# Depthwise convolution in four quarters of the matrix array, and a DRAM scratch filled in pieces inside the loop

### What is the reference?

```python
v = ALPHA * v + shortcut
attn = softmax(q @ k.T * HD ** -0.5)
x_spa = attn @ v
c3, c5, c7 = dwconv(xc, conv3_w), dwconv(xc, conv5_w), dwconv(xc, conv7_w)   # xc: v as (windows, C, 7, 7)
x_spa = 0.25 * (x_spa + c3 + c5 + c7)
xw = BETA * x_spa + v
xo = windows_back(xw)
y = silu(xo @ ffn_in_w.T) @ ffn_out_w.T
x = layernorm(THETA * y + xo)
t = x + tanh(layernorm(x) @ W_ih.T + b_ih + b_hh)      # first steps of a scan, h0 = 0
...
t = t + mixture_of_experts(layernorm(t))               # 8 experts, top 2
```

### What was edited?

- The convolution's matmuls now use all four 64x64 quarters of the array. `v_all` holds channels 32 to 63 on the other half of the partitions than before, so those channels' matmuls read one half and write the other. There are 4 groups of 16 channels (32 matmuls), each group fills two banks (one for channels 0 to 31, one for 32 to 63), and four banks are used in all instead of two. The number and the shape of the matmuls stay.
- The result lies in the bank as (window, channel) with 8 channels side by side, where it was (channel, window); so a matmul writes every eighth element, and VectorE's 8 adds go through bank and `xo` in runs of 8 elements, where they went through `xo` with a step of 64.
- Each swap is 8 DMAs of 32 KB where it was 4 of 64 KB.
- The pad rows are no longer written at the start by ScalarE's queue (14 DMAs of 2176 KB, with GpSimd waiting for all of them). SyncE writes the first 32 blocks behind the first swap, and 12 blocks in each iteration behind the swap of chunk 7; GpSimd waits for them ahead of an iteration's scatters.

```diff
-PAD_REPEAT = 16
-PAD_LOADS = NBLOCKS * BLOCK // (128 * PAD_ROWS * PAD_REPEAT)
+PAD_STEP = 12
+PAD_FIRST = NBLOCKS - ITERS * PAD_STEP
...
-    v_swapped = [sem(f"v_swapped{k}", 2 * CHUNKS, 16) for k in range(2)]
+    v_swapped = [sem(f"v_swapped{k}", 4 * CHUNKS, 16) for k in range(2)]
...
             for j in range(2):
                 for s in range(2):
-                    to, fro = slice(64 * s, 64 * s + 64), slice(64 * j, 64 * j + 64)
-                    sp.dma_start(v_all[to, row:row + 8, :].rearrange("p (q j) k -> p q j k", j=2)[:, :, j, :],
-                                 v_tok[fro, c % 2, :, s, :]).then_inc(v_swapped[c % 2].h, 16)
+                    fro = slice(64 * j, 64 * j + 64)
+                    for side in range(2):
+                        to, ch = slice(64 * (s ^ side), 64 * (s ^ side) + 64), slice(HCH * side, HCH * side + HCH)
+                        sp.dma_start(v_all[to, row:row + 8, ch].rearrange("p (q j) k -> p q j k", j=2)[:, :, j, :],
+                                     v_tok[fro, c % 2, :, s, ch]).then_inc(v_swapped[c % 2].h, 16)
...
+        def store_pads(dst, blocks):
+
+            sp.dma_start(dst.rearrange("(p r f) c -> p r (f c)", p=128, f=PAD_ROWS),
+                         pad[:].rearrange("p f c -> p (f c)").unsqueeze(1)
+                         .broadcast_to([128, blocks, PAD_ROWS * RW])).then_inc(pad_stored.h, 16)
+
+        later = rows_dram[PAD_FIRST * BLOCK:].rearrange("(n p) c -> n p c", p=PAD_STEP * BLOCK)
+
         def iteration(i, following):
...
                 swap_values(i, c)
+            store_pads(later[bass.ds(i, 1)].rearrange("a p c -> (a p) c"), PAD_STEP)
             swap_values(i, CHUNKS)

         swap_values(0, 0)
+        sp.wait_ge(pad_made.h, PRIME + 2)
+        store_pads(rows_dram[0:PAD_FIRST * BLOCK], PAD_FIRST)
...
             pool.wait_ge(vh_done.h, vh_done.upto(i, CHUNKS))
+            pool.wait_ge(pad_stored.h, pad_stored.upto(i, 1))
             scatter(i, 0, LATE // 2)
...
-        pool.wait_ge(pad_stored.h, PRIME + 16 * PAD_LOADS)
...
-        act.wait_ge(x_loaded.h, x_loaded.upto(0, 8 * GROUP))
-        act.wait_ge(pad_made.h, PRIME + 2)
-        pad_v = rows_dram.rearrange("(n p r f) c -> n p r (f c)", p=128, r=PAD_REPEAT, f=PAD_ROWS)
-        for n in range(PAD_LOADS):
-            act.dma_start(pad_v[n], pad[:].rearrange("p f c -> p (f c)").unsqueeze(1)
-                          .broadcast_to([128, PAD_REPEAT, PAD_ROWS * RW])).then_inc(pad_stored.h, 16)
...
             for n in range(8):
-                dve.wait_ge(conv_mm.h, conv_mm.upto(i, n + 1))
-                part = xo[:, :, 8 * n:8 * n + 8].rearrange("p n k -> p k n")
-                nc.vector.tensor_tensor(part, bank(n % 2).rearrange("p (k n) -> p k n", n=PAIRS), part, ALU.add
-                                        ).then_inc(conv_done.h, 1)
+                dve.wait_ge(conv_mm.h, conv_mm.upto(i, n // 2 + 1))
+                lo = HCH * (n % 2) + 8 * (n // 2)
+                nc.vector.tensor_tensor(xo[:, :, lo:lo + 8], bank(n % 4).rearrange("p (n k) -> p n k", k=8),
+                                        xo[:, :, lo:lo + 8], ALU.add).then_inc(conv_done.h, 1)
...
-            for n in range(8):
+            pe.wait_ge(sub_done.h, sub_done.upto(i, UNITS))
+            for n in range(4):
                 if n >= 2:
-                    pe.wait_ge(conv_done.h, conv_done.upto(i, n - 1))
+                    pe.wait_ge(conv_done.h, conv_done.upto(i, 2 * (n - 1)))

                 pe.sem_inc(passed.h, 1)

                 for k in range(8):
-                    for s in range(2):
-                        last = mm(bank(n % 2)[64 * s:64 * s + 64, PAIRS * k:PAIRS * k + PAIRS],
-                                  conv_m[64 * s:64 * s + 64, 8 * n + k, :], v_all[64 * s:64 * s + 64, :, 8 * n + k],
-                                  start=True, stop=True)
+                    for side in range(2):
+                        ch = HCH * side + 8 * n + k
+                        for s in range(2):
+                            held, to = slice(64 * (s ^ side), 64 * (s ^ side) + 64), slice(64 * s, 64 * s + 64)
+                            last = mm(bank(2 * (n % 2) + side)[to].rearrange("p (n k) -> p n k", k=8)[:, :, k],
+                                      conv_m[held, ch, :], v_all[held, :, ch], start=True, stop=True)
                 last.then_inc(conv_mm.h, 1)
```

More of the change, by code:

```diff
@@ L38 @@
 HW2 = CW * 2
-HALVES = IMAGES * 2
+HCH = CH // 2
 BIG = 3.0e38
@@ L353, in program @@
     pad_made = sem("pad_made")
-    pad_stored = sem("pad_stored")
     taps_step = sem("taps_step")
@@ L364, in program @@
     rows_done = sem("rows_done", 1)
+    pad_stored = sem("pad_stored", 1, 16)
     xt_mm = sem("xt_mm", 8)
@@ L384, in program @@
     o_done = sem("o_done", UNITS)
-    conv_mm = sem("conv_mm", 8)
+    conv_mm = sem("conv_mm", 4)
     conv_done = sem("conv_done", 8)
@@ L575, in _ @@
         spread_totals(ITERS)
-        sp.wait_ge(v_swapped[0].h, v_swapped[0].upto(ITERS, 4))
+        sp.wait_ge(v_swapped[0].h, v_swapped[0].upto(ITERS, 8))
         for c in range(CHUNKS):
@@ L737, in _ @@
         scatter(ITERS - 1, LATE, 8 * CHUNKS)
+        pool.wait_ge(pad_stored.h, pad_stored.upto(ITERS, 1))
         scatter(ITERS, 0, 8 * CHUNKS)
@@ L1046, in evacuate_v @@
             dve.wait_ge(vh_done.h, vh_done.upto(i, c - 1))
-            dve.wait_ge(v_swapped[c % 2].h, v_swapped[c % 2].upto(i, 4 * (c // 2)))
+            dve.wait_ge(v_swapped[c % 2].h, v_swapped[c % 2].upto(i, 8 * (c // 2)))
             nc.vector.tensor_tensor(v_tok[:, c % 2].rearrange("p q s k -> p (q s) k"),
@@ L1744, in _ @@
             for k in range(2):
-                pe.wait_ge(v_swapped[k].h, v_swapped[k].upto(i, 2 * CHUNKS))
-            for n in range(8):
+                pe.wait_ge(v_swapped[k].h, v_swapped[k].upto(i, 4 * CHUNKS))
+            pe.wait_ge(sub_done.h, sub_done.upto(i, UNITS))
+            for n in range(4):
                 if n >= 2:
-                    pe.wait_ge(conv_done.h, conv_done.upto(i, n - 1))
+                    pe.wait_ge(conv_done.h, conv_done.upto(i, 2 * (n - 1)))
                 pe.sem_inc(passed.h, 1)
                 for k in range(8):
-                    for s in range(2):
-                        last = mm(bank(n % 2)[64 * s:64 * s + 64, PAIRS * k:PAIRS * k + PAIRS],
-                                  conv_m[64 * s:64 * s + 64, 8 * n + k, :], v_all[64 * s:64 * s + 64, :, 8 * n + k],
-                                  start=True, stop=True)
+                    for side in range(2):
[4 more added lines that the diff above has]
+                                      conv_m[held, ch, :], v_all[held, :, ch], start=True, stop=True)
                 last.then_inc(conv_mm.h, 1)
```

### What does the profiler show before the change?

The page is one execution under the profiler, slowest core; times in us unless marked ns, Lnnn a source line. Parts: engine busy times, 40 slices in busy tenths (PEclk is TensorE's granted clock), DMA queues, the critical chain, the costliest instruction groups (busy, mean ns, idle before and its releaser), DMA issues.

```text
span 4635.7 us, 102715 instructions
## 1 busy us (share of the span) xinstructions
PE 3988.1 (86%) x29839; PEld 2664.5 (57%) x29839; DVE 2963.9 (64%) x7301; ACT 2358.8 (51%) x4528; POOL 2683.0 (58%) x3113
## 2 busy tenths in 40 slices
PE   0889999899998989989999999997179999999996
PEld 0757657576575666756657566574045555555553
DVE  2656657466575665746657466574168888888885
ACT  0454545545455454554544545454047666666664
POOL 1345545555455554555545555455537777777777
PEclk9999999999999999999999999998579999999998
DMA  9200101101011010110101101010022222222221
GB/s 288 53 23 17 38 16 41 32 22 38 16 41 32 23 39 15 41 32 23 40 14 41 32 23 38 15 41 16 16 63 77 74 76 74 75 75 75 74 67 29
DMA packets 358574, 215.85 MB, mean 47 GB/s; under 512 B 230355, under 2 KB 332232, under 8 KB 358138
## 3 DMA queue, kind: packets, MB, share of 16 engines
q1 hardware_dynamic: 265498, 125.82, 10.9%
q0 software_dynamic: 63744, 53.26, 4.0%
q10 hardware_dynamic: 28896, 31.20, 2.1%
HBM read 91.70 MB, written 89.99 MB: 39 GB/s over the span
## 4 chain that ended last, share of the span: by engine, by line
PE 37%; issue 17%; DVE 14%; POOL 12%; DMA 10%; ACT 5%; ACTq 2%; DVEq 2%; POOLq 1%; SPq 0%
DMA out_y<-orow,ids 8%; PE banks L1754 4%; POOL rows_scratch L691 3%; POOL k_heads L660 3%; PE banks L1574 3%; POOL v_heads L671 3%; PE banks L1498 3%; DVE weighed L1412 2%; PE banks L1528 2%; PE banks L1560 2%; ACTq L762 2%; POOL out_y L747 2%; PE banks L1563 2%; PE banks L1538 2%; PE banks L1601 2%
## 5 line engine op out<-in xcount | busy, mean ns | idle before, releaser
L691 POOL DMA_INDIRECT rows_scratch<-rows,pos_u x1096 | 1072.9, 979 | 895.4 <-DVEq L1302 479.1
L747 POOL DMA_INDIRECT out_y<-orow,ids x896 | 934.2, 1043 | 330.3 <-issue 242.6
L660 POOL TENSOR_SCALAR k_heads<-k_sb,const 128x392 f32<-128x392 f32 x516 | 310.5, 614 | 628.8 <-ACT k_sb L791 552.8
L952 ACT ACTIVATE g<-banks,bst 128x512 f32<-128x512 f32 x896 | 565.7, 684 | 194.8 <-PE banks L1830 194.6
L1498 PE MATMUL banks<-k_heads,q_diag 128*128 128x196 f32 x2048 | 474.3, 356 | 121.7 <-POOL k_heads L660 78.6
L797 ACT ACTIVATE probs<-probs 128x392 f32<-128x392 f32 x512 | 274.4, 537 | 590.7 <-DVE probs L1059 589.2
L1830 PE MATMUL banks<-xs,wst 128*128 128x512 f32 x1792 | 474.4, 407 | 74.4 <-DVE bst L1376 66.9
L1841 PE MATMUL banks<-g,w2st 128*64 128x512 f32 x1792 | 434.0, 605 | 0.0
L1498 PEld LDWEIGHTS banks<-k_heads,q_diag 128*128 128x128 f32 x2048 | 335.6, 195 | 155.8 <-DVE probs L1059 83.2
L1830 PEld LDWEIGHTS banks<-xs,wst 128*128 128x128 f32 x1792 | 321.7, 189 | 169.7 <-issue 106.3
L1055 DVE TENSOR_REDUCE mx<-banks 128x8 f32<-128x392 f32 x512 | 286.9, 560 | 106.3 <-PE banks L1498 65.9
(11 more groups left out here) (237 smaller groups left out, 7537.3 us busy)
## 6 DMA issues: line engine op xcount, KB each, us to landing
v_all<-v_tok SPq DMA_DIRECT2D x516, 64.0 KB
rows_scratch<-pad ACTq DMA_DIRECT2D x14, 2176.0 KB, 20.5
rl<-rows_scratch SPq DMA_DIRECT2D x224, 136.0 KB
w2st<-in_W2pair SPq DMA_DIRECT2D x224, 128.0 KB
x_in<-in_x SPq DMA_DIRECT2D x272, 98.0 KB
rows_scratch<-rows,pos_u POOLq DMA_INDIRECT x1096, 2.2
out_y<-orow,ids POOLq DMA_INDIRECT x896
w2st<-in_b2pair SPq DMA_DIRECT2D x224, 0.5 KB
```

Source lines behind the costliest of these rows:

```text
L660: last = nc.gpsimd.tensor_scalar(k_heads[:, c % 2, :, h, :], k_sb[:, 0], headmask[:, h:h + 1], 1.0, ALU.mult, ALU.mult)
L691: nc.gpsimd.indirect_dma_start(rows_dram, bass.IndirectOffsetOnAxis(ap=pos_u[:, col:col + 1], axis=0), rows[:, col, :], None, bounds_check ...
L747: nc.gpsimd.indirect_dma_start(out_rows, bass.IndirectOffsetOnAxis(ap=ids[:, k % 4, r:r + 1], axis=0), orow[:, k % 4, r, :], None, bounds_ ...
L952: nc.scalar.activation(g[:, k % 2, j, :], bank(j), ACT.Gelu, bias=bst[:, k % 2, j % 2, j // 2:j // 2 + 1]).then_inc(g_done.h, 1)
```

### How long did it take before?

| | before |
|---|---|
| median of 3 runs | 4637.62 us (4634.22 to 4640.95) |
| profiled execution, its own time | 4637.58 us |
| its span in the trace | 4635.7 us |
| mean granted TensorE clock | 0.957 |
| PE busy | 3988.1 us (86%) |
| DVE busy | 2963.9 us (64%) |
| POOL busy | 2683.0 us (58%) |
| ACT busy | 2358.8 us (51%) |
| DMA moved | 215.85 MB, mean 47 GB/s |

### What was expected?

The prediction took ScalarE's store-filled queue to bound the start and TensorE the convolution: 4637.6 - 55 - 108 = about 4475, with 10 us allowed for losses 4485 us. It expected between 4455 and 4580, faster at 0.93.

### What happened to the run time?

Faster: a run takes 3.6% less time than it did.

| | before | after |
|---|---|---|
| median | 4635.92 us (4631.19 to 4640.95, 8 runs) | 4469.17 us (4457.91 to 4479.28, 8 runs) |
| ratio, 95% interval | | 0.964 (0.9628 to 0.9652) |
| profiled execution, its own time | 4637.58 us | 4472.43 us |
| its span | 4635.7 us | 4470.5 us |
| mean granted TensorE clock | 0.957 | 0.954 |

What follows compares the result with a forecast made beforehand.

Steps and rivals of the forecast that it cites:

- The start: Start of the kernel: evacuation about 65 us sooner without ScalarE's pad stores, about 10 us given back in iteration 0; 55 us.
- The convolution was bound by TensorE: Convolution in each iteration: 192 records in 10.81 us, 56 ns each, so 14.5 us for all, plus waits.
- Four quarters double the rate: Convolution matmuls: a group of 64 records takes 1.8 us; with shorter adds, 6.8 us less an iteration, 108 over 16.
- Adds of 0.70 us: VectorE's convolution adds: without the step of 64 elements, 0.70 us each instead of 1.25.
- this case at 4530: Convolution adds staying at 1.25 us: they bound the stage, which saves 3.4 us; the kernel takes about 4530 us.
- If the quarters ran no faster: 4572 us: Convolution matmuls at today's rate: only the shorter last adds count, about 0.7 us an iteration; 4572 us.
- The way to end slower: Convolution matmuls writing every eighth element take twice as long: 14 us more an iteration, about 4800 us; slower given 0.05.
- No cost in the loop: Iterations of the loop: doubled swaps and pad stores lie in SyncE's idle time, with no term in the sum.
- 10 us for losses: Whole kernel: an allowance added to the sum of about 4475 us, giving the forecast 4485.
- sum of 4475: Whole kernel: 4637.6 less 55 for the start and 108 for the convolutions, about 4475 us before losses.

### Why was the prediction right?

The main cause is that the convolution's matmuls run on four quarters of the array at once instead of two, interleaved one by one: 256 records take 7.6 us instead of 14.6. With that taken back (two quarters and the four swaps that go with them, everything else as changed) the kernel took 4576 us instead of 4469, which is 107 of the 167 us. The other cause is that ScalarE's queue no longer holds the 31 MB of pad stores at the start: that part alone made the kernel 55 us faster.

- **The start, forecast at 65 us sooner with 10 given back.** The prediction read from the trace that ScalarE was held by its stores to 112.6 us though all else was ready at 67.7, and that the small loads took 1.35 us each only while the stores ran. Both held: ScalarE began at 47.1 instead of 112.6, 65.5 us sooner, and the loads took 0.60 us. What came back was 11.0 us, in one wait of 11.1 us of VectorE for a swap that stood behind the store of 4.4 MB and 16 loads of x on SyncE's queue. 55 was forecast and 54.5 came.
- **The convolution was bound by TensorE.** So it was: with two quarters and adds of half the length the stage still took 15.8 us of 16.4, and VectorE waited 2.26 us before each pair of adds.
- **Four quarters double the rate.** The prediction took this as the likeliest case and had no row for it, so it was assumed and came true. The trace of before held a hint that merged rows hide. A mean of 56 ns looked like matmuls that run one behind the other, since 64 columns at the pace of the 392-column projections (0.66 us for two records) are 54 ns. The single records say otherwise: before, two started 7 ns apart and then none for about 104 ns; after, four start close together (within 20 ns at first) every 111. Ordered one quarter after the other, the same matmuls started 111 ns apart within a quarter and the kernel took 4717 us. So a quarter's own turn of about 111 ns sets the rate, and the number of quarters that take their turns together divides it. Whether halves that write the same bank take turns was tried too: with two quarters on banks of their own 256 records took 14.36 us, with shared banks 14.38. The Trainium skill, "TensorEngine Tiling (Array Packing)", Key Properties, states that different tiles can load weights and multiply in parallel; the trace agrees, with four records started within 20 ns. The same skill's "TensorE: Matmul & The Clock Gate", section "LDWEIGHTS (loading the stationary operand)", gives a weight load as its columns over 1.2 ns, so 53 ns for 64; with the 54 ns of the columns an estimate of 107 ns, near the 111 measured. But this sum does not hold up. With one quarter at a time TensorE's granted clock fell to its lower level, 1.2 GHz of 2.4, during the convolution. At that level a 392-column record starts 654 ns behind the one before it instead of 332, so 64 columns would take 107 ns and the sum 160, yet the same 256 records kept their pace. What makes up the 111 ns stays open.
- **Adds of 0.70 us.** They took 0.68. With the old layout of bank and adds under four quarters they took 1.24 us, bounded the stage, and the kernel took 4518.5 us: 49 us of the gain hang on the layout. The prediction priced this case at 4530; it stood 11 us high because it took 3.4 us saved an iteration, and 4.2 were (16.38 less 12.20).
- **If the quarters ran no faster: 4572 us.** Two quarters alone gave 4576.
- **The way to end slower, a matmul slowed by writing every eighth element.** It is not slowed: 128 records took 3.78 us with results 8 apart and 3.78 with results side by side.
- **No cost in the loop: not quite, and that the sum came so close is in part luck.** The prediction put the doubled swaps and the 16 pad stores in SyncE's idle time, at nothing, and allowed 10 us for losses. From one convolution to the next an iteration became 6.3 us shorter while the convolution alone became 6.9 shorter; with the end of phase 1, 10.5 us were given back outside the convolutions. The prediction said nothing of phase 2, and that took 11.2 us less than before (1181.2 instead of 1192.4 from its first expert matmul to its last). The two cancel, so 4469 came, near the prediction's sum of 4475 without the allowance. Each is read from one trace of each kernel, and no run shows the cause of either.

The gains add up within the intervals: the start alone gave 55 us, the convolution alone 103 (99 to 113), both together 167. The 8 us that 55 and 103 fall short of 167 are about the size of what phase 2 became shorter by, which it did only where the doubled swaps and the pad stores on SyncE stood together (1181 to 1185 us in three kernels, 1190 to 1193 in the five others).

### What carries over to other kernels?

Small matmuls with new weights each time go at the pace of one quarter's turn (111 ns here for 64x64 weights and 64 columns in fp32), divided by the quarters that are issued in alternation. So lay operands out for all four, interleave them matmul by matmul, and then look at once at what empties the banks: the adds at a step of 64 elements would have kept back 49 of the 167 us. A queue that an engine shares with bulk stores holds that engine as well: look for an engine whose first work comes long after its inputs, and put the stores where the queue has idle time, not ahead of a load that something waits for.

### What did the runs show of the hardware that was not expected?

- Two halves that write one bank at the same time did not take turns: 14.38 us for 256 records with shared banks, 14.36 with banks of their own, and records of the two halves started 7 ns apart either way. The Trainium skill, "TensorEngine Tiling (Array Packing)", "Gotcha 1: PSUM Pressure", says that different row tiles cannot access the same PSUM bank simultaneously; here the measurement decides, for two row tiles that also write different partitions.
- Matmuls that read the same half of the partitions and write different ones overlapped too: in the changed kernel four records start within 20 ns, so all four quarters run at once, and each shares its rows with another. The Trainium skill, "TensorE: Matmul & The Clock Gate", "The mechanism", says that a weight load overlaps with running matmuls only when the row groups differ. This trace does not decide that: the record of a load starts within 3 ns of a matmul's record even inside one quarter (with one quarter at a time, loads at 130, 240 and 353 ns and matmuls at 128, 238 and 351), and all four quarters may load, and then multiply, in step.
- With one quarter at a time the granted clock of TensorE went to its lower level (1.2 GHz of 2.4) in all 16 convolutions, about 2 to 4 us after the first matmul, though PE was busy throughout, and the mean over the kernel fell to 0.918. The convolution's pace did not change with it. The windows view shows two of these convolutions in whole, and then the first in two parts, ahead of the fall and behind it (us, PE and PEld busy, clock, DMA share, GB/s). A record that crosses an edge is counted in both parts:

```profile
172.43:195.33 22.90, 22.90 (x256) 22.70 (x256) 0.58 0.00 1
374.95:397.91 22.96, 22.96 (x256) 22.76 (x256) 0.56 0.00 1
```
```profile
172.43:176.26 3.83, 3.83 (x42) 3.83 (x43) 1.00 0.00 0
176.26:195.33 19.07, 19.07 (x216) 18.87 (x214) 0.50 0.01 2
```

The projections of the same kernel do change with the clock. Here are the same two records at the lower level and at the upper one, and the clock around them:

```profile
1088.27 1.51 PE L1480 MATMUL banks<-xT,wq 128*128 128x392 f32 x2
1097.55 0.82 PE L1480 MATMUL banks<-xT,wq 128*128 128x392 f32 x2
```
```profile
1088.30:1090.90 2.60, 2.60 (x6) 1.32 (x5) 0.47 (x1) 1.01 (x1) 0.00 (x0) 0.50 0.25 41
1097.60:1099.70 2.10, 1.76 (x8) 0.83 (x7) 1.94 (x6) 2.06 (x6) 0.95 (x3) 1.00 0.34 107
```

The longer stage, from the first matmul to the first transpose, accounts for 16 x (24.29 - 9.47) = 237 of that kernel's 248 us. The other 11 may be the clock, which stays low until 27 to 30 us after the first matmul: from the first transpose to the first matmul of the feed-forward that kernel takes 6.31 us in the mean of its 16 iterations, the changed kernel 5.56, so 12 us in all. No run isolates the clock.
